# Rotary turn of queries and keys: a matmul with a signed permutation in place of VectorE's shuffle

### What does this kernel compute?

```python
def _rope(x):
    ...
    cos = jnp.concatenate([jnp.cos(ang), jnp.cos(ang)], axis=-1)[None, :, None, :]
    sin = jnp.concatenate([jnp.sin(ang), jnp.sin(ang)], axis=-1)[None, :, None, :]
    x1, x2 = jnp.split(x, 2, axis=-1)
    rot = jnp.concatenate([-x2, x1], axis=-1)
    return x * cos + rot * sin
...
q = (query @ wq.T + bq).reshape(b, ql, H, D)
k = (key @ wk.T + bk).reshape(b, sl, H, D)
v = (value @ wv.T + bv).reshape(b, sl, H, D)
q = _rope(q)
k = _rope(k)
...
scores = jnp.einsum('bqhd,bkhd->bhqk', q, k) / np.sqrt(D) + mask
attn = jax.nn.softmax(scores, axis=-1)
out = jnp.einsum('bhqk,bkhd->bqhd', attn, v).reshape(b, ql, E)
return out @ wo.T + bo
```

### What does the change do?

The exchange of halves becomes a matmul with a constant 128x128 matrix of 0, 1 and -1 (turn), which is part of the constants loaded at the start. For each batch TensorE multiplies it with Qb once (200 columns) and with Kb twice (361 columns each), in full precision, into the front's banks. VectorE multiplies the result by the sine straight from PSUM. The shuffles, the copy Qs, and GpSimd's sine product Ks are gone, the signs move from the sine tables into the matrix. The second key projection waits for the product of the queries, and the value projections wait for the products of the keys, where they waited for the copies. GpSimd's order within a batch is changed a little.

```diff
--- before.py
+++ after.py
@@ -1429,8 +1429,7 @@
 
 
     X, T, mask_all = res["X"], res["T"], res["mask_all"]
-    ident = con["ident"]
-    turn = [c + HD1 // 2 if c % HD1 < HD1 // 2 else c - HD1 // 2 for c in range(32)]
+    ident, turn = con["ident"], con["turn"]
     cos, sin, causal = con["cos"], con["sin"], con["causal"]
     cos_q = con["cos_q"].rearrange("p (o s) -> p o s", o=2)
     sin_q = con["sin_q"].rearrange("p (o s) -> p o s", o=2)
@@ -1490,11 +1489,9 @@
         xT = sb("xT", [P, DC, S])
         Kb = sb("Kb", [P, DC, SC])
         Kc = sb("Kc", [P, DC, SC])
-        Ks = sb("Ks", [P, DC, SC])
         KT = sb("KT", [P, 2, DC, SC])
         Qb = sb("Qb", [P, DC, S])
         Qc = sb("Qc", [P, 2, DC, S])
-        Qs = sb("Qs", [P, DC, S])
         QT = sb("QT", [P, 2, 2, DC, S])
         pad = sb("pad", [P, DC, SP1 - SC])
         V = sb("V", [KC1, 2, 2 * VW])
@@ -1525,6 +1522,7 @@
         logits_ps = tail_ps[:S, 480:480 + E]
         xT_ps = front[0][:, 0:DC * S].rearrange("p (j s) -> p j s", j=DC)
         q_ps = front[0][:, 0:DC * S]
+        q_turn_ps = front[0][:, DC * S:2 * DC * S]
 
         pool_tally = res["pool_tally"]
         dve_tally = res["dve_tally"]
@@ -1548,7 +1546,8 @@
         k_done = sem("k_done")
         q_done = sem("q_done")
         v_done = sem("v_done")
-        Ks_ready = sem("Ks_ready")
+        k_turned = sem("k_turned")
+        q_turned = sem("q_turned")
         Kb_ready = sem("Kb_ready")
         Qb_ready = sem("Qb_ready")
         Kc_ready = sem("Kc_ready")
@@ -1651,10 +1650,6 @@
                     pool.wait_ge(Kb_ready, DC * b + m + 1)
                     nc.gpsimd.tensor_tensor(out=Kc[:, m, :], in0=Kb[:, m, :], in1=cos, op=ALU.mult).then_inc(Kc_ready, 1)
 
-                def k_sin(b, m):
-                    pool.wait_ge(Kb_ready, DC * b + m + 1)
-                    nc.gpsimd.tensor_tensor(out=Ks[:, m, :], in0=Kb[:, m, :], in1=sin, op=ALU.mult).then_inc(Ks_ready, 1)
-
                 def k_add(b, turn_of, m):
                     pool.wait_ge(Kc_ready, DC * b + m + 1)
                     pool.wait_ge(k_turn_read, DC * b + m + 1)
@@ -1674,14 +1669,12 @@
                         gather(g)
                     if is_within(f):
                         q_cos(f)
-                        k_sin(f, 0)
                         k_cos(f, 0)
                         q_add(f, other)
-                        k_sin(f, 1)
-                        k_add(f, other, 0)
                     if is_within(g):
                         x_rstd(g)
                     if is_within(f):
+                        k_add(f, other, 0)
                         k_cos(f, 1)
                     if is_at_least(b, 1):
                         t_scale(t)
@@ -1697,14 +1690,10 @@
                 nc.gpsimd.memset(V[:, :, :], 0.0).then_inc(set_up, 1)
                 pool.wait_ge(set_up, 3)
                 pool.wait_ge(weights_in, 16 * N_WEIGHTS)
-                gather(0)
-                x_rstd(0)
-                add_bo(0)
-                gather(1)
-                k_sin(0, 0)
-                k_sin(0, 1)
-                x_rstd(1)
-                add_bo(1)
+                for b in range(2):
+                    gather(b)
+                    x_rstd(b)
+                    add_bo(b)
                 q_cos(0)
                 k_cos(0, 0)
                 q_add(0, 0)
@@ -1840,10 +1829,14 @@
                             last = mm(q_ps[:, m * S:(m + 1) * S], wq[:, c, m * P:(m + 1) * P], xT[:, c, :], start=(c == 0), stop=(c == 1))
                     last.then_inc(q_done, 1)
 
+                def turn_queries(b):
+                    pe.wait_ge(Qb_ready, DC * (b + 1))
+                    mm(q_turn_ps, turn, Qb[:, :, :].rearrange("p m s -> p (m s)"), start=True, stop=True).then_inc(q_turned, 1)
+
                 def keys(b, m):
                     pe.wait_ge(c_split, DC * (b + 1))
                     if m == 1:
-                        pe.wait_ge(Qb_ready, DC * (b + 1))
+                        pe.wait_ge(q_turn_read, b + 1)
                     ms = slice(m * P, (m + 1) * P)
                     terms = [t for c in range(DC) for t in
                              three_terms(wk_h[:, c, ms], wk_l[:, c, ms], ctxT_h[:, c, 0:SC1], ctxT_l[:, c, 0:SC1])]
@@ -1851,9 +1844,13 @@
                         last = mm(front[1 - m][:, 0:SC1], w, x, start=(n == 0), stop=(n == len(terms) - 1))
                     last.then_inc(k_done, 1)
 
+                def turn_keys(b, m):
+                    pe.wait_ge(Kb_ready, DC * b + m + 1)
+                    mm(front[1 - m][:, 0:SC], turn, Kb[:, m, :], start=True, stop=True).then_inc(k_turned, 1)
+
                 def values(b, j):
                     if j < 2:
-                        pe.wait_ge(Kb_ready, DC * b + j + 1)
+                        pe.wait_ge(k_turn_read, DC * b + j + 1)
                     else:
                         pe.wait_ge(V_ready, NC1 * b + 1)
                     js = slice(j * KC1, (j + 1) * KC1)
@@ -1872,8 +1869,12 @@
                         c_transposes(b, 1)
                     if s == 2:
                         keys(b, 0)
+                        turn_queries(b)
                     if s == 3:
+                        turn_keys(b, 0)
                         keys(b, 1)
+                    if s == 4:
+                        turn_keys(b, 1)
                     if s == 5:
                         values(b, 0)
                         values(b, 1)
@@ -2017,15 +2018,13 @@
                     v.drain()
 
                 def q_turn(b, turn_of):
-                    wait_apart(dve, Qb_ready, DC * (b + 1), dve_tally)
-                    v.stream_shuffle(Qs[:, :, :], Qb[:, :, :], turn)
-                    v.drain()
-                    v.tensor_tensor(QT[:, turn_of, :, :, :], Qs[:, None, :, :].broadcast_to([P, 2, DC, S]),
+                    dve.wait_ge(q_turned, b + 1)
+                    v.tensor_tensor(QT[:, turn_of, :, :, :], q_turn_ps.rearrange("p (m s) -> p m s", m=DC)[:, None, :, :].broadcast_to([P, 2, DC, S]),
                                     sin_q[:, :, None, :].broadcast_to([P, 2, DC, S]), ALU.mult).then_inc(q_turn_read, 1)
 
                 def k_turn(b, turn_of, m):
-                    wait_apart(dve, Ks_ready, DC * b + m + 1, dve_tally)
-                    v.stream_shuffle(KT[:, turn_of, m, :], Ks[:, m, :], turn).then_inc(k_turn_read, 1)
+                    dve.wait_ge(k_turned, DC * b + m + 1)
+                    v.tensor_tensor(KT[:, turn_of, m, :], front[1 - m][:, 0:SC], sin, ALU.mult).then_inc(k_turn_read, 1)
 
                 def v_evacuate(b, turn_of, j):
                     halves = V[:, turn_of, :].rearrange("p (o x) -> p o x", o=2)[:, :, j * D:(j + 1) * D]
@@ -2500,7 +2499,7 @@
                     sp.wait_ge(stored[s], 16 * (B // NB))
 
 
-PACK = [("tri", S), ("ones", S), ("iota8", E), ("row_no", 1), ("spare", 2 * B), ("cos", SC), ("sin", SC), ("causal", SC), ("cos_q", 2 * S), ("sin_q", 2 * S)]
+PACK = [("tri", S), ("ones", S), ("iota8", E), ("row_no", 1), ("spare", 2 * B), ("cos", SC), ("sin", SC), ("causal", SC), ("cos_q", 2 * S), ("sin_q", 2 * S), ("turn", P)]
 PACK_W = sum(n for _, n in PACK)
 
 
@@ -2521,12 +2520,15 @@
     t["causal"] = np.where(np.arange(SC)[None, :] > p, NEG_INF, 0.0)
     half_of = np.where(np.arange(2)[None, :, None] == (p[:, :, None] // HD1) % 2, -1.0 / np.sqrt(HD1), 0.0)
     t["cos_q"] = (half_of * t["cos"][:, None, 0:S]).reshape(P, 2 * S)
-
-
-    second = np.where(p % HD1 < HD1 // 2, 1.0, -1.0)
-    t["sin_q"] = (-second[:, :, None] * half_of * t["sin"][:, None, 0:S]).reshape(P, 2 * S)
-    t["sin"] = second * t["sin"]
-
+    t["sin_q"] = (half_of * t["sin"][:, None, 0:S]).reshape(P, 2 * S)
+
+    turn = np.zeros((P, P))
+    for c in range(P):
+        if c % HD1 < HD1 // 2:
+            turn[c + HD1 // 2, c] = -1.0
+        else:
+            turn[c - HD1 // 2, c] = 1.0
+    t["turn"] = turn
     return np.concatenate([t[n].astype(np.float32) for n, _ in PACK], axis=1)
```

### Where does the old version spend its time?

The page is one execution under the profiler, slowest core; times in us unless marked ns, Lnnn a source line. Parts: engine busy times, 40 slices in busy tenths (PEclk is TensorE's granted clock), DMA queues, the critical chain, the costliest instruction groups (busy, mean ns, idle before and its releaser), DMA issues. The chain is left out here.

```text
span 2789.6 us, 58551 instructions
## 1 busy us (share of the span) xinstructions
PE 2403.7 (86%) x18566; PEld 1883.0 (68%) x18566; DVE 1671.6 (60%) x5190; ACT 1306.2 (47%) x3319; POOL 684.8 (25%) x879
## 2 busy tenths in 40 slices
PE   5999999999999699699999999996203999999960
PEld 4777777777777499677777777774102888888850
DVE  4666666666666455357777777775622555555534
ACT  3555555555555355267777777774001333333310
POOL 0121212121211340134444444441053000000027
PEclk9999999999999799879999999997556999999985
DMA  5211100000000144100000000001011322222113
GB/s 145 89 54 53 65 14 20 14 20 14 19 15 10 50 131 135 51 22 21 20 20 20 20 20 20 20 20 46 0 57 52 104 86 79 77 75 75 31 46 110
DMA packets 109275, 135.56 MB, mean 49 GB/s; under 512 B 12540, under 2 KB 96548, under 8 KB 109092
## 3 DMA queue, kind: packets, MB, share of 16 engines
q1 hardware_dynamic: 96904, 114.79, 13.6%
q0 software_dynamic: 12288, 19.72, 2.5%
HBM read 96.75 MB, written 37.68 MB: 48 GB/s over the span
## 5 line engine op out<-in xcount | busy, mean ns | idle before, releaser
L1775 ACT ACTIVATE a_prob<-a_prob,a_low 100x361 f32<-100x361 f32 x512 | 301.2, 590 | 10.4 <-DVE a_low L2041 10.4
L2041 DVE CUSTOM_DVE_ANT_0 a_prob<-a_scores,a_mask 100x361 f32<-100x361 f32 x512 | 251.3, 528 | 64.7 <-PE a_scores L1927 36.9
L1943 PEld LDWEIGHTS a_pt<-ident,a_prob 100*121 100x121 f32 x1536 | 188.0, 189 | 141.2 <-issue 97.7
L1791 ACT ACTIVATE a_PT<-a_pt 121x600 f32<-121x600 f32 x256 | 172.0, 672 | 153.9 <-PE a_pt L1943 150.2
L1943 PE MATMUL a_pt<-ident,a_prob 100*121 100x100 f32 x1536 | 232.0, 288 | 1.4 <-ACT a_PT L1791 1.3
L1927 PE MATMUL a_scores<-a_KT,a_QT 32*100 32x361 f32 x1024 | 226.0, 516 | 5.4 <-POOL a_KT L1661 4.6
L422 ACT ACTIVATE a_prob<-a_prob,a_low 100x461 f32<-100x461 f32 x256 | 173.7, 679 | 94.9 <-DVE a_low L754 94.9
L754 DVE CUSTOM_DVE_ANT_0 a_prob<-a_scores,a_mask 100x461 f32<-100x461 f32 x256 | 153.2, 637 | 103.5 <-PE a_scores L605 95.8
L1410 DVE TENSOR_TENSOR e_sg<-e_sg,e_up 128x500 f32<-128x500 f32 x128 | 86.4, 675 | 213.4 <-ACT e_sg L1367 213.3
L2458 POOL DMA_INDIRECT c_got<-eout,c_idx x64 | 66.2, 1034 | 595.0 <-DVE c_idx L2467 579.4
L1367 ACT ACTIVATE e_sg<-e_gate 128x500 f32<-128x500 f32 x128 | 75.3, 588 | 276.2 <-PE e_up L1321 261.3
(11 more groups left out here) (310 smaller groups left out, 6759.1 us busy)
## 6 DMA issues: line engine op xcount, KB each, us to landing
a_ctx_in<-in_ctx SPq DMA_DIRECT2D x64, 256.0 KB, 2.7
e_rows<-disp SPq DMA_DIRECT2D x24, 500.0 KB
eout<-e_y SPq DMA_DIRECT2D x96, 125.0 KB
raw_up<-in_W SPq DMA_DIRECT2D x8, 1024.0 KB, 10.2
raw_down<-in_W SPq DMA_DIRECT2D x8, 1024.0 KB, 5.3
raw_up<-in_pre SPq DMA_DIRECT2D x8, 1024.0 KB, 10.3
raw_gate<-in_gate SPq DMA_DIRECT2D x8, 1024.0 KB, 12.5
raw_down<-in_post SPq DMA_DIRECT2D x8, 1024.0 KB, 15.2
```

The lines of the kernel that those rows point to most:

```text
L1775: nc.scalar.activation(prob[:, k % 8, 0:SC], prob[:, k % 8, 0:SC], ACT.Exp, bias=low[:, k % 8:k % 8 + 1], scale=-1.0, accum_out=rsum[:, tu ...
L1791: nc.scalar.activation(PT[:, PT_SLOT[s], :, :], pt_ps[:KC1, :, 0:NC1 * S], ACT.Copy).then_inc(PT_ready, 1)
L1943: last = nc.tensor.transpose(pt_ps[:KC1, r, c * S:(c + 1) * S], prob[:, k % 8, c * KC1:(c + 1) * KC1], ident[:S, :S])
L2041: v.tensor_tensor_reduce(out=prob[:, k % 8, 0:SC], in0=scores_ps[SCORE_BANK[k]][:S, 0:SC], in1=mask[:, turn_of, :], scale=1.0, scalar=FLT_ ...
```

### How long did it take before?

| what | value |
|---|---|
| median of 3 runs | 2790.88 us (2790.11 to 2791.43) |
| time of the profiled execution | 2791.43 us, its span 2789.6 us |
| TensorE matmul busy | 2403.7 us (86%) |
| VectorE busy | 1671.6 us (60%) |
| ScalarE busy | 1306.2 us (47%) |
| GpSimd busy | 684.8 us (25%) |
| shuffle of a 128x361 key tile, line 2028 | 565 ns |
| shuffle of the 128x200 queries, line 2021 | 377 ns |
| sine product of a 128x361 key tile on GpSimd, line 1656 | 822 ns |

### What happened to the run time?

Change in run time: +1.6%.

| | before | after |
|---|---|---|
| median | 2791.15 us (2790.11 to 2793.8, 4 runs) | 2833.8 us (2833.5 to 2838.41, 4 runs) |
| profiled execution, its span | 2791.43, 2789.6 us | 2832.99, 2831.2 us |
| steady period of one batch | 22.69 and 22.75 us in turn, 22.72 on average | 24.19 and 24.21 us in turn, 24.20 on average |
| VectorE busy | 1671.6 us | 1657.5 us |
| GpSimd busy | 684.8 us | 636.0 us |

The changed kernel is slower by 42.7 us, a ratio of 1.0155 (95% interval 1.0138 to 1.0173).

A forecast was written before the change was run, and what follows sets the result against it. The prediction took TensorE to bound the second attention: added matmuls of 1.70 us per batch, 54 us over 32, less 4 us hidden, leave 50 us. It forecast 2841 us, 1.8% slower, in a range of 2826 to 2857.

The forecast's parts named there:

- TensorE bounds the second attention: Second attention, 1360 to 1900 us: TensorE busy for all 540 us at full clock, matmul groups starting back to back.
- The removed work: Per batch, a shuffle and its drain on VectorE and two sine products on GpSimd, engines with time to spare: worth nothing.
- The new waits: Waits for Q and K copies and VectorE's product: about 1.5 us of work ahead, so met; otherwise a few tenths per batch.
- The price of a matmul: Three added TensorE matmuls per batch, two instructions each, 0.194 us at 200 columns, 0.327 at 361: 1.70 us, 54 over 32.
- Four microseconds were taken off for hidden work: Weight loader waits, about 1.3 us per batch, lie nearly all under running matmuls; little hides, so 4 us off leaves 50.

### Why was the prediction right, and where its sum was off?

The change costs TensorE time, and nearly nothing else. Added to the kernel before with nobody reading their results, the three full-precision matmuls per batch alone made the average period 24.21 us against 22.72 (the change makes it 24.20), and the time 2835.9 us against 2790.6. The change measured 2833.8 against 2791.2, a loss of 42.7 us.

**TensorE bounds the second attention.** The prediction said so from a busy share of 100% at full clock and from groups that start back to back. It holds: with the new matmuls issued twice the average period grew by 1.55 us more (to 25.76), after 1.48 us for the first set. An engine with gaps would have taken the first set much more cheaply than the second.

**The removed work is worth nothing.** It said that the shuffles and sine products lie on engines with time to spare. It holds: with them kept and the matmuls added, the period was the same within 0.01 us. In the changed kernel VectorE waits longer for scores instead, 46.0 us in a stretch of 540 us where it waited 15.4.

**The new waits are met.** It said that the copies and VectorE's product have about 1.5 us of other TensorE work ahead of them. It holds: with all the waits in place and turning matmuls of only 8 columns, the average period was 23.16 us, 1.04 of the 1.48 us less, and with the matmuls at full width but no engine waiting for them it was no shorter than with the change.

**The price of a matmul was set too high.** The prediction drew a line through the groups of 100 and 256 columns and came to 1.70 us per batch, 54 us in all. The three products lengthened their steps by 0.35, 0.59 and 0.62 us, and the average period grew by 1.48 us, 47.5 us over 32 batches. The line has two parts: 0.00083 us per column, which for the added 2 x (200 + 361 + 361) columns gives 1.52 us, and a constant of 0.029 us per instruction, which for six gives 0.17. Only the first part was paid at 200 and 361 columns. At 8 columns, where the columns themselves take almost nothing, the three products still cost 0.44 us per batch, so a fixed cost shows at narrow matmuls and vanishes at wide ones, which a straight line can't follow. Why it does so, no run shows. By the Trainium skill, "FP8 and Floating Point Precision", section TensorE Precision Notes, true FP32 takes four passes through the array, and by the Trainium skill, "TensorE: Matmul & The Clock Gate", section "Wait — 56ns, not 53.3ns?", the start-to-start distance of warm (full-clock) matmuls is the columns divided by 2.4 GHz and about 2.5 ns more; an estimate by the two pages, without the 2.5 ns, is 4 x (200 + 361 + 361) / 2.4 GHz = 1.54 us. The trace agrees within 4%, with 1.48 us per batch for the first set and 1.55 for the second.

**Four microseconds were taken off for hidden work, and about two were hidden.** The first set cost 0.07 us per batch less than the second, 2 us over 32 batches. It did not come from where the prediction looked: the waits of the weight loader for ScalarE's exponentials were 24.4 us in the stretch before and 24.4 us after. The high price and this step partly cancelled: 50 us were forecast, 47.5 are what the steady periods cost.

**The clock was not in the sum.** The second attention begins at the lower level (granted clock 0.50, 1.2 GHz). In three profiled executions the kernel before was there until 1218 to 1219 us (1218.8 in the one compared here); the changed kernel left it at about 1205.0. A score group starts 1.46 us ahead of the transposes behind it at 0.50 (1202.52 to 1203.98 us in the kernel before) and 0.78 ahead at 1.00, so 13.8 us at the lower level do the work of 7.4 at the upper, and the earlier rise gives back an estimated 6.4 us. The traces bear it out: from the first query projection to the third, the changed kernel takes 54.72 us where the kernel before took 58.67. That is 3.95 us less in spite of two batches' added matmuls, which cost 3.0 us at the steady price; together about 7 us.

**How firm the 42.7 us are.** The early rise goes with the early matmuls in the profiled executions: the kernel before with the same matmuls in its first three batches alone rose at about 1205 us too, and took 2791.0 us against 2790.1 in spite of the extra work. But the kernel before also has runs with a higher mean clock and nothing added: its 26 runs beside the experiments go from 2780 us at 0.929 to 2796 at 0.923, while the changed kernel had 0.928 or 0.929 in all five of its. At equal mean clock the gap is larger: in one session the fastest run of the kernel before (2780.45 us, 0.929) and that of the kernel with the matmuls added in every batch (2832.68 us, 0.929) lie 52 us apart. Where the 5 us beyond the steady periods' 47.5 arise isn't known, as no trace of a 2780 us run was kept. So it is in part luck that the medians lie within 8 us of the forecast: the sum left the clock out, and how much of it comes back varies from run to run.

### What carries over to other kernels?

Before moving an operation to another engine, ask which engine's stream is full in that stage: here removing about 0.4 us of shuffles per batch from a VectorE that was busy for three quarters of the time gained nothing, and 1.5 us more on a full TensorE cost 1.5 us per batch. A permutation as a matmul in full precision costs its columns like any other, though its matrix holds only 0, 1 and -1. Price wide matmuls by their columns, not by a line through short ones, and count as free only gaps between the starts of matmuls, not waits of the weight loader. Compare the average over many periods, as single periods can alternate.

### What did the runs show of the hardware?

- A full-precision matmul is two instructions in the trace. At 1.00 of the clock one of 361 columns lengthens the stream of TensorE by 0.59 to 0.62 us, one of 200 columns by 0.35, and one of 8 columns still by 0.12 to 0.21 (from transposes to the next scores, against the kernel before).
- The moment at which the granted clock rises after the start of a stage was 1218 to 1219 us in three profiled executions of one kernel, and 1203 to 1209 in one each of five others with matmuls added ahead of it. In all of them TensorE had worked without a gap since 1188 to 1191 us. The kernel with the matmuls of 8 columns, which carries the rest of the change too, rose at 1203, so the amount of added work doesn't explain it, and the traces don't show what does.
- The time of one and the same kernel follows its mean granted clock: 2780 us at 0.929 and 2796 at 0.923 for the kernel before, 2796 at 0.928 and 2817 at 0.921 for the one with 8 columns.
